# Setting and loading the second layer's first stacks during the first mixture's combination, in a two-layer attention and mixture kernel

### What is the reference?

```python
x = x + xattn0(layernorm(x), ctx, ctx, mask)   # 16 heads of 16
x = x + ffn0(layernorm(x))                     # 8 experts, 2 chosen, layernorm of the result
x = x + xattn1(layernorm(x), ctx, ctx)
x = x + ffn1(layernorm(x))                     # 32 experts, 4 chosen, plus a shared one
# xattn: softmax(q k' / scale) v per head, then the output projection
# ffn0:  h = gelu(ln(x w1 + b1)); y = h w2 + b2; ln(sum of weight * y + x)
```

### Which lines change?

The pair of stacks that layer 1's batch 0 uses gets a place at the top of SBUF and is set in `combine_first`, one head per step on GpSimd (256 columns of each stack; before, the key stack was set on VectorE in two halves). SyncE loads the pair at step 9 of 12 of that stage. In `attention` the setting and the first loads fall away for this layer; the second pair is set there as before. The block that clears semaphores now stands ahead of the combination. The tables of the first mixture change their place in SBUF. In `experts_first` the register is read ahead of the two waits.

```diff
@@ -516,7 +516,16 @@
     kv.psum.close()
 
 
-def attention(p, c, l, R, fill, F=None):
+def load_stacks(sp, c, l, k_stack, q_stack, b, part, loaded):
+
+    heads = slice(part * HM, (part + 1) * HM)
+    for name, buf, parts in (("kd", k_stack, (0, 1, 0)), ("qd", q_stack, (0, 0, 1))):
+        for row, hl in enumerate(parts):
+            src = c[f"{name}{l}"][hl, bass.ds(b, 1), part].rearrange("o (e h) t -> (o e) (h t)", h=HM)
+            sp.dma_start(buf[row * DH:(row + 1) * DH, heads].rearrange("e h t -> e (h t)").bitcast(fp32), src).then_inc(loaded, 16)
+
+
+def attention(p, c, l, R, fill, F=None, early=None):
 
 
 
@@ -533,7 +542,6 @@
     HH = H // 2
     assert HH == HM
     start = p.top
-    KS, QS = zip(*[[p.sb(f"{n}_stack{l}{u}", [P, H, S], fp32r) for n in "kq"] for u in (0, 1)])
     V = [p.sb(f"v{l}{u}", [P, TB, H, HV], fp32) for u in (0, 1)]
     NMAX = [p.sb(f"neg_max{l}{u}", [P, TB, H], fp32) for u in (0, 1)]
     if in_rows:
@@ -548,10 +556,17 @@
     RINV = p.sb(f"rinv{l}", [P, TB, H], fp32)
     O = p.sb(f"attn{l}", [P, TB, D], fp32)
     OT = p.sb(f"attn_t{l}", [P, KT, S], fp32)
+    below_stacks = p.top
+    KS, QS = [None, None], [None, None]
+    for u in (1, 0):
+        if u == 0 and early:
+            KS[0], QS[0] = early
+        else:
+            KS[u], QS[u] = (p.sb(f"{n}_stack{l}{u}", [P, H, S], fp32r) for n in "kq")
+    if fill:
+        p.top = below_stacks
+        tables_over_stacks(p, c)
     p.top = start
-    if fill:
-        tables_over_stacks(p, c)
-        p.top = start
     psum = ExitStack()
     ps_s = [psum.enter_context(nc.psum_tensor(f"ps_s{l}{u}", [P, TB, S], fp32)) for u in (0, 1)]
     ps_p = [psum.enter_context(nc.psum_tensor(f"ps_p{l}{u}", [P, TB, S], fp32)) for u in (0, 1)]
@@ -613,7 +628,7 @@
         @block.gpsimd
         def _(pool):
 
-            for heads in (slice(0, HH), slice(HH, H)):
+            for heads in (() if early else (slice(0, HH), slice(HH, H))):
                 nc.gpsimd.memset(QS[0][:, heads].bitcast(fp32), 0.0).then_inc(q_rows_set, 1)
             nc.gpsimd.memset(QS[1][:].bitcast(fp32), 0.0).then_inc(q_rows_set, 1)
             pool.wait_ge(q_rows_set, 3)
@@ -657,12 +672,7 @@
 
                 if exists(b, -2):
                     sp.wait_ge(shifted, (b - 2) * H + (part + 1) * HH)
-                heads = slice(part * HH, (part + 1) * HH)
-                for name, buf, parts in (("kd", KS[u], (0, 1, 0)), ("qd", QS[u], (0, 0, 1))):
-                    for row, hl in enumerate(parts):
-                        src = c[f"{name}{l}"][hl, bass.ds(b, 1), part].rearrange("o (e h) t -> (o e) (h t)", h=HH)
-                        sp.dma_start(buf[row * DH:(row + 1) * DH, heads].rearrange("e h t -> e (h t)").bitcast(fp32), src)\
-                            .then_inc(loaded[u][part], 16)
+                load_stacks(sp, c, l, KS[u], QS[u], b, part, loaded[u][part])
 
             def load_v(b, u):
 
@@ -680,7 +690,7 @@
             sp.dma_start(R.gate[:], p.dram[f"m{l}_gate_w"]).then_inc(R.gate_loaded, 16)
             if l == 0:
                 sp.dma_start(R.shift[:], across_partitions(p.dram["m0_ln_b"], D)).then_inc(R.shift_loaded, 16)
-            for part in (0, 1):
+            for part in (() if early else (0, 1)):
                 sp.wait_ge(q_rows_set, part + 1)
                 sp.wait_ge(k_rows_set, part + 1)
                 load(0, 0, part)
@@ -1514,10 +1524,13 @@
 
 def tables_over_stacks(p, c):
 
-    c["w2"] = p.sb("m0_w2", [P, E0, HT0, D], fp32)
+    pair = 2 * H * S * 4
+    second = p.top
     for n, w in (("b1", H0), ("b2", D)):
         c["m0_" + n] = p.sb(f"m0_{n}b", [P, E0, w], fp32)
-    c["above_tables"] = p.top
+    assert p.top <= second + pair
+    c["below_tables"], p.top = second, second + pair
+    c["w2"] = p.sb("m0_w2", [P, E0, HT0, D], fp32)
     c["tables_loaded"] = p.sem("m0_tables_loaded")
 
 
@@ -1615,7 +1628,6 @@
                      nc.vector.tensor_tensor(UNUSED[:], c["tile_row"][:], tile_limit[:], ALU.is_ge))
             together(nc.vector.tensor_scalar(UNUSED[:], UNUSED[:], float(EMPTY), -1.0, ALU.mult, ALU.add))
     psum.close()
-    p.top = c["above_tables"]
 
 
 def experts_first(p, c):
@@ -1642,6 +1654,7 @@
     ve = p.sb("h_var", [P, NB], fp32)
     hold = p.sb("hold", [1, 1], fp32)
     rs = p.sb("h_rstd", [P, NB], fp32)
+    assert p.top <= c["below_tables"]
     p.top = start
     psum = ExitStack()
     ps_x, ps_h, ps_t, ps_y = ([psum.enter_context(nc.psum_tensor(f"ps_m0{n}{u}", [P, 512], fp32)) for u in (0, 1)]
@@ -1662,9 +1675,9 @@
         def _(sp):
             def load(j, u):
 
+                row = sp.value_load(ROW[0:1, bass.ds(j, 1)], min_val=0, max_val=E0 * N - P)
                 sp.wait_ge(x_turned, j + 1)
                 sp.wait_ge(row_made, j * 2 + 2)
-                row = sp.value_load(ROW[0:1, bass.ds(j, 1)], min_val=0, max_val=E0 * N - P)
                 sp.dma_start(xg[u][:], c["slots_in0"][bass.ds(row, P), :]).then_inc(x_loaded[u], 16)
 
             def clear(j, u):
@@ -1813,7 +1826,7 @@
     return (j - u) // buffers
 
 
-def combine_first(p, c):
+def combine_first(p, c, early):
 
 
     nc = p.nc
@@ -1823,6 +1836,7 @@
     NF = 4
     LAG_ADD, LAG_CENTER = 2, 1
     AFTER_KV, AFTER_STATS, AFTER_Q = 2, 3, 8
+    LOAD_STACKS = 9
     yk = [p.sb(f"y_rows{n}", [P, K0, TB, D], fp32) for n in range(NB)]
     f = [p.sb(f"ffn{n}", [P, D], fp32) for n in range(NF)]
     gain = p.sb("m0_ln_gb", [P, D], fp32)
@@ -1831,7 +1845,11 @@
     ve = p.sb("f_var", [P, NF], fp32)
     rs = p.sb("f_rstd", [P, NF], fp32)
     kv, q = KeysAndValues(p, c, 1), Queries(p, c, 1)
+    k_stack, q_stack = early
+    assert p.top <= c["early_stacks"]
     p.top = start
+    q_rows_set, k_rows_set = p.sem("q_rows_set1"), p.sem("k_rows_set1")
+    stacks_loaded = [p.sem(f"kqv_loaded10{part}") for part in (0, 1)]
     loaded = p.sem("ln_loaded")
     y_loaded = [p.sem(f"y_loaded{n}") for n in range(NB)]
     first, used = p.sem("y_first_used"), p.sem("y_rows_used")
@@ -1861,6 +1879,13 @@
                     kv.store(sp, s - 1, (s - 1) % 2)
                 if s >= 4:
                     q.store(sp, s - 4, s % 2)
+                if s == LOAD_STACKS:
+                    sp.wait_ge(q_rows_set, 2)
+                    sp.wait_ge(k_rows_set, 2)
+                    sp.wait_ge(kv.stored[0], 2 * kv.STORES)
+                    sp.wait_ge(q.stored[0], 2 * 32)
+                    for part in (0, 1):
+                        load_stacks(sp, c, 1, k_stack, q_stack, 0, part, stacks_loaded[part])
             kv.end(sp)
             q.end(sp)
 
@@ -1890,6 +1915,15 @@
                     u = s % NF
                     pool.wait_ge(var_done, s + 1)
                     nc.gpsimd.tensor_tensor(rs[:, u:u + 1], ve[:, u:u + 1], c["minus_half"][:, 0:1], ALU.pow).then_inc(rstd_done, 1)
+                if s < H:
+                    rows = slice(s, s + 1)
+                    last = s == H - 1
+                    ins = nc.gpsimd.memset(q_stack[:, rows].bitcast(fp32), 0.0)
+                    if last:
+                        ins.then_inc(q_rows_set, 2)
+                    ins = nc.gpsimd.memset(k_stack[:, rows].bitcast(fp32), 1.0)
+                    if last:
+                        ins.then_inc(k_rows_set, 2)
                 if s >= AFTER_STATS and (s - AFTER_STATS) % TB == 0:
                     b = (s - AFTER_STATS) // TB
                     q.invert(pool, b + 1, range(b * TB, (b + 1) * TB))
@@ -2377,16 +2411,19 @@
         p.top = kept
         place_first(p, c)
         experts_first(p, c)
-        p.top = kept
-        combine_first(p, c)
+        p.renew_semaphores()
         p.top = lasting
-        p.renew_semaphores()
         routing_results(p, c, 1, E1, K1)
         routing = Routing(p, c, 1, E1, K1)
         shared = Gated(p, c)
-        kept = p.top
-        attention(p, c, 1, routing, None, shared)
+        second = p.top
+        c["early_stacks"] = p.top = p.limit - 2 * H * S * 4 - 4096
+        early = [p.sb(f"{n}_stack10", [P, H, S], fp32r) for n in "kq"]
         p.top = kept
+        combine_first(p, c, early)
+        p.top = second
+        attention(p, c, 1, routing, None, shared, early)
+        p.top = second
         shared.open()
         experts_second(p, c, routing, shared)
         p.stack.close()
```

### What did one profiled run look like?

How to read it: one execution, slowest core, us unless ns; L and a number is a source line. 1 busy time by engine, 2 the same in 40 slices (tenths; PEclk the granted TensorE clock), 3 DMA queues, 4 the chain that set the end, 5 groups by cost and what they waited for, 6 DMA issues and landing times. The chain is left out here.

```text
span 1234.9 us, 23558 instructions
## 1 busy us (share of the span) xinstructions
PE 952.0 (77%) x6065; PEld 753.7 (61%) x6066; DVE 741.6 (60%) x2320; ACT 498.8 (40%) x1040; POOL 440.3 (36%) x537
## 2 busy tenths in 40 slices
PE   2948899898528999984845997888507999999883
PEld 2836677676314666663734775666306888888783
DVE  3556467665526666656937676776625666666564
ACT  1412344445203444431521654455205666666530
POOL 1030013332412443342212114244443666666633
PEclk9967899999658999996985999999758999999997
DMA  5887877885722333316749766573127666666154
GB/s 196 297 206 173 180 167 192 189 208 204 267 78 94 105 120 121 122 64 200 270 149 167 158 125 162 117 182 118 44 86 213 206 202 211 204 198 197 54 190 157
DMA packets 128853, 203.49 MB, mean 165 GB/s; under 512 B 15436, under 2 KB 93976, under 8 KB 125456
## 3 DMA queue, kind: packets, MB, share of 16 engines
q1 hardware_dynamic: 116464, 172.54, 50.8%
q0 software_dynamic: 10624, 27.80, 6.5%
q10 hardware_dynamic: 1696, 2.36, 0.6%
HBM read 109.98 MB, written 93.72 MB: 165 GB/s over the span
## 5 line engine op out<-in xcount | busy, mean ns | idle before, releaser
L900 DVE TENSOR_REDUCE neg_max<-ps_s 128x2 f32<-128x512 f32 x256 | 171.5, 686 | 91.8 <-PE ps_s L736 81.0
L1048 ACT ACTIVATE probs<-ps_p 128x512 f32<-128x512 f32 x256 | 150.6, 598 | 182.7 <-PE ps_p L764 178.3
L736 PE MATMUL ps_s<-k_stack,q_stack 65*128 65x256 f32 (+1 forms) x512 | 136.8, 366 | 33.2 <-DMA q_stack<-qd 21.0
L764 PE MATMUL ps_p<-q_stack,k_stack 128*128 128x256 f32 x512 | 126.6, 332 | 0.0
L736 PEld LDWEIGHTS ps_s<-k_stack,q_stack 65*128 65x128 f32 (+1 forms) x512 | 98.5, 215 | 44.6 <-issue 21.0
L2205 POOL DMA_INDIRECT expert_parts<-ye,sum_row x96 | 105.3, 1097 | 25.1 <-issue 25.1
L1508 POOL DMA_INDIRECT slots_in<-m_xn,slot x96 | 94.9, 989 | 33.6 <-issue 33.6
L764 PEld LDWEIGHTS ps_p<-q_stack,k_stack 128*128 128x128 f32 x512 | 100.0, 195 | 10.9
L1736 ACT ACTIVATE ht<-ps_m0ht,m_ln 128x128 f32<-128x128 f32 x160 | 60.2, 457 | 91.4 <-PE ps_m0ht L1707 91.4
L1699 PE MATMUL ps_m0h<-m_w,xgt 128*128 x160 | 81.0, 630 | 10.8 <-ACT xgt L1729 9.5
L1269 POOL TENSOR_TENSOR m_rstd<-m_var,minus_half 128x2 f32<-128x2 f32 x16 | 11.6, 724 | 206.6 <-DVE m_var L1263 198.6
(11 more groups left out here) (279 smaller groups left out, 2465.9 us busy)
## 6 DMA issues: line engine op xcount, KB each, us to landing
m_w<-in_m_w SPq DMA_DIRECT2D x96, 256.0 KB, 3.5
slots_in<-zero_row SPq DMA_DIRECT2D x8, 2176.0 KB, 10.2
k_stack<-kd SPq DMA_DIRECT2D x96, 128.0 KB, 4.5
q_stack<-qd SPq DMA_DIRECT2D x96, 128.0 KB, 6.1
slots_in<-zero_row SPq DMA_DIRECT2D x40, 272.0 KB, 2.7
xe<-slots_in SPq DMA_DIRECT2D x32, 272.0 KB, 2.6
kd<-k_parts SPq DMA_DIRECT2D x32, 256.0 KB, 2.7
vd<-v_ones SPq DMA_DIRECT2D x16, 512.0 KB, 3.7
```

What stands on the lines that cost most here:

```text
L736: last = nc.tensor.matmul(bank[:, qt], QS[u][0:rows, n, qt * P:(qt + 1) * P], KS[u][0:rows, n], start=not masked, stop=not masked or qt == ...
L764: last = nc.tensor.matmul(bank[:, kt], KS[u][:, h, kt * P:(kt + 1) * P], QS[u][:, h], start=in_rows and not masked, stop=not masked and in ...
L900: nc.vector.tensor_reduce(NMAX[u][:, :, n], ps_s[n % 2][:], AX.X, ALU.max, negate=True).then_inc(reduced, 1)
L1048: nc.scalar.activation(PT[:, h % NP], ps_p[h % 2][:], ACT.Exp).then_inc(probs_done, 1)
```

### What were the times without the change?

| | us |
|---|---|
| median of 3 runs | 1234.58 (1233.1 to 1238.26) |
| the profiled execution's own time | 1236.7 |
| span of that execution's profile | 1234.9 |
| TensorE, VectorE, ScalarE, GpSimd busy | 952.0, 741.6, 498.8, 440.3 |
| experts of the first layer | 359 to 557 |
| combination and projections | 560.5 to about 641 |
| attention of the second layer begins | 645.3 |
| one read of a tile's first row (L1667), 40 times | 0.27 |

### What happened to the run time?

| | before | changed |
|---|---|---|
| median of 8 runs each, us | 1233.71 (1230.11 to 1238.26) | 1226.76 (1224.23 to 1228.97) |
| span of the profiled execution, us | 1234.9 | 1227.2 |

What follows compares the result with a forecast made beforehand. The prediction took the second attention's serial opening, which nothing else could hide, as what bounds the time; 6.2 + 0.3 + 0.5 - 0.7 = 6.3 us saved gave 1228.0 us, 8 times in 10 between 1223.5 and 1233.

Steps and rivals of the forecast that it cites:

- The opening: Start of the second attention: stacks set and loaded beforehand bring the first maximum 6.2 us forward, plus a few tenths.
- VectorE's own preparation ends the wait: Second attention's start: scores run at once, VectorE's second stack is set at 646.42 instead of 651.13, 4.7 us forward.
- the extra tenths for scores that already wait: Second attention's start: the first two scores are already waiting at the first maximum, worth 0.3 us in the sum.
- The setting on GpSimd during the combination: Combination: about 0.45 us of added GpSimd work per tile, hidden in 1.35 us of idle time.
- The early loads: End of the combination: twelve loads near 628 to 633 us make the last query store later, 0.7 us allowed.
- The clearing of semaphores: Moves from one end of the combination to the other and costs the same there.
- The register read: Tile loads in the experts stage: reading earlier shortens only loads that TensorE waits for; 0.27 us per read, 0.5 counted.
- TensorE's one matmul row of waits for a tile's rows: Experts stage: past the start TensorE waits for a load only once, for 4.5 us.
- The forecast's way to a slower kernel: Fills hold VectorE 7 us, early loads hold last query store some 5: about 1241 us; slower by over 0.5%: 0.07.

### Why was the prediction right in its sum and wrong in two of its terms?

The forecast was 1228.0 us with a range of 1223.5 to 1233.0; 1226.76 was measured. The direction and the sum held. The sum had four terms: 6.2 us and 0.3 for the second attention's opening, 0.5 for the register read, and 0.7 off for early loads that delay a store. Two of them were far off, with opposite signs, and so the agreement of the total to 1.2 us is partly luck. With what the stages measured (5.9, none, 3.8 to 4.6 and 4.0 off) and 0.8 for the moved clearing of the semaphores, the sum is 6.5 to 7.3 us, and 7.0 were measured.

**The main cause is the register read ahead of the waits, and after it the shorter opening of the second attention, less what the early loads took back.** With the register read alone the kernel took 1228.55 us beside 1234.4, 5.8 us less, 3.8 of them in the stage of the 40 tiles. With the stacks set and loaded early and the register read as before, it took 1232.13, 2.3 us less (1.5 to 5.9 by the interval): about 6 us were won at the opening, and part of it was lost just ahead of it, 4.0 us in the changed kernel.

**The opening, forecast at 6.2 us and a few tenths: right.** The reasoning was that VectorE's own preparation ends the wait once the first stacks are ready. From the block's start to the first maximum it was 12.4 us and is 6.5, and from the start to the first shifted scores 26.8 and 20.8. VectorE's preparation moved forward by 4.3 us instead of 4.7, and the extra tenths for scores that already wait do not show: both gains are 5.9 to 6.0 us. The kernels that had stacks loaded early all show 20.8 to 20.9.

**The setting on GpSimd during the combination, forecast as hidden: not contradicted.** The fills took 0.31 us each instead of the estimated 0.22. VectorE was busy for 55.9 us in that stage before and after, so the fills did not hold it up. The stage took 76.3 to 81.5 us with the fills and 74.5 to 80.4 without, and a cost of a microsecond or so cannot be told from that scatter.

**The early loads, allowed 0.7 us: this step failed.** No row stood behind the 0.7. The forecast asked when the twelve loads would be issued, and that was right (624.9 to 630.8 us, ahead of the last query store). It did not ask how long they occupy the DMA engines. They kept them full until 639 us at 131 to 133 GB/s, and the last four query stores waited behind them; the last one, issued at 635.6 us, landed 6.4 us later, where it had taken 2.5. SyncE waited 5.9 us for query stores where it had waited 2.0. From VectorE's last query part to the attention's start it took 7.8 us; with the loads left to the attention's opening, or with only six of them early, it took 3.8. So the price was 4.0 us. With six loads early the kernel took 1223.22 us, 11.2 less than before: the delay was gone and the opening still short.

**The clearing of semaphores, forecast to cost the same at the other end: about right.** The gap before the combination grew from 4.5 to 7.4 us, and the close, from VectorE's last query part to the attention, fell from 7.5 to 3.8 where no load disturbed it: 2.9 against 3.7.

**The register read, counted at 0.5 us: the worst miss in proportion.** The forecast took TensorE's one matmul row of waits for a tile's rows (4.5 us, once) as all that the load's lateness costs, and the read's 0.27 us as all that could be saved. Both were wrong. The read stood in a ring: VectorE frees the tile's buffer (part_row), SyncE reads and issues, the rows land 2.2 us later, TensorE turns them and multiplies, and VectorE goes on with the result. Between the first two it was 0.81 us and became 0.17, so the read with its address arithmetic had cost 0.64 us, not 0.27. And a late landing hardly shows as a wait for the DMA: that was 0.2 us on the weight loads. The cost came one step on. TensorE's queue reads the tile's expert number into a register only behind those weight loads, and 0.6 us of that was exposed in 14 tiles between 400 and 540 us, and in 9 with the row's read moved alone. The profile puts these waits down to ScalarE's copy, but that copy is of a tile that the waiting matmuls do not use. The stage fell from 198.5 to 194.7 us. That the ring binds is shown by the run; that TensorE's own read is the exposed part is read from the traces and was not tested.

**The forecast's way to a slower kernel did not come about as a whole, but half of it did.** It had the fills holding up VectorE for 7 us and the early loads holding the last query store for 5, for about 1241 us (its own terms add up to 1240). The fills did not hold up VectorE; the early loads did hold the store, by 4.0 us.

One thing was not in the forecast at all. The first layer's attention is 4.5 us shorter in the profile after than in the one before. The new places in SBUF alone, timed, gave 1233.63 us beside 1234.86 (ratio 0.9991, 0.9973 to 1.0009), so this is not counted as a cause of the measured 7.0 us, though up to three microseconds of it cannot be excluded.

### What carries over to other kernels?

Whoever moves a load into an earlier stage should ask how long it keeps the DMA engines, by the rate that this kind of load has in the trace, and what else must land before that stage can end; here all twelve early held the end of the stage up by 4.0 us, and six of the twelve by nothing that shows, with the same gain behind it (1223.22 us in the median against 1226.76, with intervals that touch). A register read between a wait and the DMA that it guards belongs ahead of the wait, and its worth is read from the distance between release and issue, times the turns in which the ring binds, not from the engine's waits for the DMA. Where a profile puts a wait down to an engine, it is worth checking in the kernel whether the waiting instruction needs that result at all. And where a sum of terms agrees with a measured time, the stages have to be compared one by one before the terms are believed.

### What did the runs show of the hardware?

Twelve loads of 128 KB, each into 16 partitions, moved at 131 to 133 GB/s with the DMA engines' busy share at 0.98 to 1.04; the query stores behind them, of 256 KB from 128 partitions each, went at 349 GB/s with a share of 0.99. A busy share near 1 says nothing about bytes.

SyncE's register read took 0.27 us by its row and 0.64 us between the wait's end and the DMA's issue, with the address arithmetic.

VectorE's instructions in the combination took the same time with 32 GpSimd fills of 0.31 us beside them (55.9 us busy in both kernels).

In the first attention a higher clock went with a longer wait later on. The three profiles with a granted clock of 1.00 from 115 to 122 us have a wait of 5.9 to 7.4 us for the maxima at about 130 us, and the five with 0.55 to 0.76 have at most 1.5 us. The three are also those with the old places in SBUF, so that the clock is the cause is not shown.
